# V products between Q's matmuls, and a first part of Wo inside the last attention steps

### What does this kernel compute?

```python
def _L0_attn_ref(hidden_states, Wq, Wk, Wv, Wo):
    ...  # q, k, v = hidden_states @ Wq, Wk, Wv; rotary embedding on q, k
    k = jnp.repeat(k, groups, axis=1)
    v = jnp.repeat(v, groups, axis=1)
    scores = jnp.einsum('bhqd,bhkd->bhqk', q, k) / np.sqrt(HEAD_DIM)
    allowed = (j <= i) & (i - j <= SLIDING_WINDOW // 2)
    scores = jnp.where(allowed[None, None], scores, jnp.float32(-1e+30))
    probs = jax.nn.softmax(scores, axis=-1)
    out = jnp.einsum('bhqk,bhkd->bhqd', probs, v)
    out = out.transpose(0, 2, 1, 3).reshape(B, S, NUM_HEADS * HEAD_DIM)
    return out @ Wo

x = x + _L0_attn_ref(_layernorm(x, axis=-1), Wq, Wk, Wv, Wo)
x = x + _L0_ffn_ref(_layernorm(x, axis=-1), ...)   # silu(x Wg) * (x Wu), then Wd
```

### What was edited?

The five fillings of a group alternate between the two banks, and the V products use `pr1`. In the step that holds them they stand between the two halves of the Q matmuls, ahead of the transposes of the step before. VectorE evicts them one step earlier in its own order. In the last 32 steps each step gets 6 matmuls of the first 512 columns of Wo, over heads 0 to 23 (the weight slabs kq 0 to 2); VectorE adds the residual to each of the 8 sums in `x0e`, and the Wo stage starts its first column block with slab kq 3. The ring is refilled behind these slabs only when all 8 sums are done.

```diff
--- before.py
+++ after.py
@@ -80,7 +80,7 @@
 def pt_bank(n):
 
 
-    return (n % 5 + (n % 5 >= 2)) % 2
+    return n % 5 % 2
 
 
 def k_steps(n):
@@ -148,6 +148,7 @@
 
     xo = sb("xo", [128, NHT * TOK], BF16, OFF_A)
     x1 = sb("x1", [128, 8 * H], BF16, OFF_A)
+    x0e = [sb(f"x0e{i}", [128, 512], F32, OFF_A + i * 8 * KB + 6 * KB) for i in range(8)]
     hT = sb("hT", [128, 32 * TOK], BF16, OFF_A)
 
     kT = [sb(f"kT{g}", [128, LTOK], BF16, OFF_SL + (g + 1) * 8 * KB) for g in range(NKV)]
@@ -248,6 +249,9 @@
     v_at = sem("v_at")
 
     x0_ld = [sem(f"x0_ld{i}") for i in range(4)]
+    xe_ld = sem("xe_ld")
+    t_po = sem("t_po")
+    v_po = sem("v_po")
     t_wo = sem("t_wo")
     t_o = sem("t_o")
     v_o = sem("v_o")
@@ -315,15 +319,21 @@
         sync.dma_start(masks[:], mk_in[:]).then_inc(q_ld, 16)
 
 
+        sync.wait_ge(t_q, 2 * NH)
+        for tt in range(8):
+            sync.dma_start(x0e[tt][:], x0s[HALO + tt * 128:HALO + (tt + 1) * 128, 0:512]
+                           ).then_inc(xe_ld, 16)
         sync.wait_ge(v_at, 64)
-        for i in range(-4, 64):
+        for i in range(4):
+            sync.dma_start(x0c[i][:], x0s[HALO + i * 128:HALO + (i + 1) * 128, 512:1024]
+                           ).then_inc(x0_ld[i], 16)
+        for i in range(64):
             oc, tt = i // 8, i % 8
-            if i >= 0:
-                sync.wait_ge(v_o, i + 1)
-                sync.dma_start(scr_x1[tt * 128:(tt + 1) * 128, oc * 512:(oc + 1) * 512],
-                               x1[:, tt * H + oc * 512:tt * H + (oc + 1) * 512]
-                               ).then_inc(x_st if oc < 7 else xl_st[tt], 16)
-            if i + 4 < 64:
+            sync.wait_ge(v_o, i + 1)
+            sync.dma_start(scr_x1[tt * 128:(tt + 1) * 128, oc * 512:(oc + 1) * 512],
+                           x1[:, tt * H + oc * 512:tt * H + (oc + 1) * 512]
+                           ).then_inc(x_st if oc < 7 else xl_st[tt], 16)
+            if 8 <= i and i + 4 < 64:
                 oc, tt = (i + 4) // 8, (i + 4) % 8
                 sync.dma_start(x0c[i % 4][:], x0s[HALO + tt * 128:HALO + (tt + 1) * 128,
                                                   oc * 512:(oc + 1) * 512]
@@ -430,12 +440,12 @@
             b = 5 * s + j
             idx, i = b // 20, b // 4 % 5
             if b % 4 == 0:
-                if i < 2 and idx >= 1:
-                    tensor.wait_ge(a_pe, 5 * (idx - 1) + 4 + i)
-                elif i == 3 and idx >= 1:
+                if i >= 2:
+                    tensor.wait_ge(a_pe, 5 * idx + i - 1)
+                elif idx >= 1 and i == 0:
+                    tensor.wait_ge(a_pe, 5 * idx)
+                elif idx >= 1:
                     tensor.wait_ge(v_at, idx)
-                elif i >= 2:
-                    tensor.wait_ge(a_pe, 5 * idx + (0, 0, 2, 1, 3)[i])
             tensor.matmul(pr[pt_bank(b // 4)][:, b % 4 * 128:(b % 4 + 1) * 128],
                           probs[s % 3][:, j * 128:(j + 1) * 128], diag[s % 4][:],
                           start=True, stop=True).then_inc(t_tb, 1)
@@ -443,13 +453,32 @@
     def attend(tensor, idx):
         g, qt = idx // 8, idx % 8
         tensor.wait_ge(a_pe, 5 * idx + 5)
-        if idx < NAS // 4 - 1:
-            tensor.wait_ge(a_pe, 5 * idx + 6)
         p4 = pT[idx % 2].ap().rearrange("p (h j q) -> p h j q", h=GQ, j=5)
         for j in range(5):
-            mm = tensor.matmul(pr[0][:], vB[g][:, (qt + j) * 128:(qt + j + 1) * 128], p4[:, :, j, :],
+            mm = tensor.matmul(pr[1][:], vB[g][:, (qt + j) * 128:(qt + j + 1) * 128], p4[:, :, j, :],
                                start=(j == 0), stop=(j == 4))
         mm.then_inc(t_pv, 1)
+
+    def wo_part(tensor, u, lo, hi):
+
+        tt = u // 4
+        if u % 4 == 0 and lo == 0:
+            if tt == 0:
+                tensor.wait_ge(v_at, 48)
+                for kq in range(3):
+                    n = NKVS + NH + kq
+                    tensor.wait_ge(w_ld[n % 3], 16 * (n // 3 + 1))
+            if tt < 2:
+                tensor.wait_ge(v_rq, 3 * (2 * NH - 1 + tt))
+            else:
+                tensor.wait_ge(v_po, tt - 1)
+        for i in range(lo, hi):
+            dt = u % 4 * 6 + i
+            mm = tensor.matmul(pq[tt % 2][:], attnT[:, dt * TOK + tt * 128:dt * TOK + (tt + 1) * 128],
+                               w[(NKVS + NH + dt // 8) % 3][:, dt % 8 * 512:(dt % 8 + 1) * 512],
+                               start=(dt == 0), stop=(dt == 23))
+        if u % 4 == 3 and hi == 6:
+            mm.then_inc(t_po, 1)
 
     def x1_transposes(tensor, tt):
         for q in range(4):
@@ -489,30 +518,39 @@
             scores(tensor, s)
             if e < 8 * NH:
                 q_part(tensor, e, 0, 4)
-            if s >= 1:
+            else:
+                wo_part(tensor, e - 8 * NH, 0, 3)
+            if s >= 5 and s % 4 == 1:
+                attend(tensor, s // 4 - 1)
+            elif s >= 1:
                 p_transposes(tensor, s - 1)
             if e < 8 * NH:
                 q_part(tensor, e, 4, 8)
+            else:
+                wo_part(tensor, e - 8 * NH, 3, 6)
             if s >= 5 and s % 4 == 1:
-                attend(tensor, s // 4 - 1)
+                p_transposes(tensor, s - 1)
         p_transposes(tensor, NAS - 1)
         attend(tensor, NAS // 4 - 1)
 
 
         tensor.wait_ge(v_at, 64)
         for oc in range(7):
-            for kq in range(4):
+            for kq in range(3 if oc == 0 else 0, 4):
                 n = NKVS + NH + 4 * oc + kq
                 tensor.wait_ge(w_ld[n % 3], 16 * (n // 3 + 1))
                 for tt in range(8):
                     if kq == 0 and oc >= 1:
                         tensor.wait_ge(v_o, 8 * (oc - 1) + tt + 1)
+                    elif oc == 0 and tt < 2:
+                        tensor.wait_ge(v_po, 7 + tt)
                     for kk in range(8):
                         dt = kq * 8 + kk
                         mm = tensor.matmul(po[tt][:],
                                            attnT[:, dt * TOK + tt * 128:dt * TOK + (tt + 1) * 128],
                                            w[n % 3][:, kk * 512:(kk + 1) * 512],
-                                           start=(dt == 0), stop=(dt == NHT - 1))
+                                           start=(kk == 0 and kq % 4 == (3 if oc == 0 else 0)),
+                                           stop=(dt == NHT - 1))
                     if kq == 3:
                         mm.then_inc(t_o, 1)
                     elif tt == 7:
@@ -668,15 +706,24 @@
         g, qt = idx // 8, idx % 8
         vector.wait_ge(t_pv, idx + 1)
         vector.tensor_copy(attnT3[:, g * GQ:(g + 1) * GQ, qt * 128:(qt + 1) * 128],
-                           pr[0].ap().rearrange("p (h q) -> p h q", h=GQ)).then_inc(v_at, 1)
+                           pr[1].ap().rearrange("p (h q) -> p h q", h=GQ)).then_inc(v_at, 1)
+
+    def wo_evict(vector, tt):
+        vector.wait_ge(t_po, tt + 1)
+        if tt == 0:
+            vector.wait_ge(xe_ld, 128)
+        vector.tensor_tensor(x0e[tt][:], pq[tt % 2][:], x0e[tt][:], ALU.add).then_inc(v_po, 1)
 
     def x1_evict(vector, i):
         oc, tt = i // 8, i % 8
         blk = x1[:, tt * H + oc * 512:tt * H + (oc + 1) * 512]
         vector.wait_ge(t_o, i + 1)
-        vector.wait_ge(x0_ld[i % 4], 16 * (i // 4 + 1))
-        vector.tensor_tensor(blk, po[tt if oc < 7 else tt % 2][:], x0c[i % 4][:],
-                             ALU.add).then_inc(v_o, 1)
+        if oc >= 1:
+            vector.wait_ge(x0_ld[i % 4], 16 * (i // 4 - 1))
+        else:
+            vector.wait_ge(v_po, tt + 1)
+        vector.tensor_tensor(blk, po[tt if oc < 7 else tt % 2][:],
+                             x0c[i % 4][:] if oc >= 1 else x0e[tt][:], ALU.add).then_inc(v_o, 1)
         vector.wait_ge(v_o, i + 1)
         vector.bn_stats(bst2[:, tt * 48 + oc * 6:tt * 48 + oc * 6 + 6], blk).then_inc(v_os, 1)
 
@@ -777,9 +824,13 @@
             k = NPRE // 4 - 1 + s // 4
             if k < 2 * NH:
                 q_rope(vector, k, s % 4)
-            if s >= 6 and s % 4 == 2:
+            if s >= 5 and s % 4 == 1:
                 attn_evict(vector, s // 4 - 1)
+            u = NPRE + s - 8 * NH
+            if u >= 4 and u % 4 == 0:
+                wo_evict(vector, u // 4 - 1)
         diagonal(vector, NAS - 1)
+        wo_evict(vector, 7)
         attn_evict(vector, NAS // 4 - 1)
 
 
@@ -945,8 +996,10 @@
                 continue
             if m >= NKVS + NH:
                 oc, kq = (m - NKVS - NH) // 4, (m - NKVS - NH) % 4
-                if kq < 3:
-                    gpsimd.wait_ge(t_wo, 3 * oc + kq + 1)
+                if kq < 3 and oc == 0:
+                    gpsimd.wait_ge(t_po, 8)
+                elif kq < 3:
+                    gpsimd.wait_ge(t_wo, 3 * oc + kq - 2)
                 else:
                     gpsimd.wait_ge(t_o, 8 * oc + 8)
             elif m >= NKVS:
```

### What does the profiler show before the change?

One profiled execution on the slowest core, in us unless ns is written; L12 is line 12 of the kernel. 1 busy time (PEld: TensorE's weight loads), 2 busy tenths in 40 slices (PEclk: granted clock), 3 DMA queues, 4 the chain that ended last, 5 costly groups with the idle time before them and its releaser, 6 DMA issues.

```text
span 5471.7 us, 65398 instructions; the slowest of 8 cores (5459.4 to 5471.7 us)
## 1 busy us (share of the span) xinstructions
PE 5151.2 (94%) x25504; PEld 2400.8 (44%) x25504; DVE 3333.2 (61%) x2860; ACT 603.5 (11%) x1026; POOL 42.6 (1%) x84
## 2 busy tenths in 40 slices
PE   4999888886899899999999999999999999999999
PEld 2444444443344444444444444444444444444444
DVE  5323555554121476666677777766767777666687
ACT  4101444444100200000000000000000000000000
POOL 0000000000000000000000000000000000000000
PEclk7999999997899999999999999999999999999999
DMA  6333222221367465555568875555557886555598
GB/s 204 62 54 65 39 39 39 39 39 24 77 138 139 105 183 161 162 163 164 164 187 218 218 209 162 164 163 160 162 156 229 238 243 188 160 162 162 176 302 262
DMA packets 192782, 818.19 MB, mean 150 GB/s; under 512 B 51552, under 2 KB 68064, under 8 KB 115936
## 3 DMA queue, kind: packets, MB, share of 16 engines
q1 hardware_dynamic: 124128, 637.82, 40.7%
q0 software_dynamic: 11520, 83.89, 9.8%
q10 hardware_dynamic: 56832, 92.29, 5.2%
HBM read 830.70 MB, written 58.72 MB: 163 GB/s over the span
## 4 chain that ended last, share of the span: by engine, by line
PE 89%; issue 4%; ACT 3%; DVE 3%; DMA 1%; ACTq 0%; DVEq 0%; SPq 0%
PE pp L564 43%; PE pp L583 22%; PE po L512 7%; PE pkv L381 6%; PE pq L406 6%; PE pr L450 2%; PE pr L439 1%; DVE nmx L775 1%; ACT pT L881 1%; DMA x0st<-x0s 1%; ACT probs L873 1%; PE po L526 1%; PE ps L421 1%; DVE bst L596 1%; PE ps L422 0%
## 5 line engine op out<-in xcount | busy, mean ns | idle before, releaser
L564 PE MATMUL pp<-x2nT,wb 128*128 128x512 bf16 x10976 | 2369.5, 379 | 0.0
L564 PEld LDWEIGHTS pp<-x2nT,wb 128*128 128x128 bf16 x10976 | 1074.0, 98 | 1295.0
L583 PE MATMUL pp<-hT,wb 128*128 128x512 bf16 x5504 | 1188.4, 379 | 0.0
L734 DVE TENSOR_TENSOR wb<-qf,szg 128x2048 bf16<-128x2048 f32 x344 | 788.6, 2292 | 314.1 <-PE pp L564 280.7
L583 PEld LDWEIGHTS pp<-hT,wb 128*128 128x128 bf16 x5504 | 538.6, 98 | 649.4
L726 DVE TENSOR_TENSOR qf<-qw,szg 128x2048 f32<-128x2048 int32 x344 | 785.8, 2284 | 11.5 <-DMA qw<-qgu_in 11.5
L406 PE MATMUL pq<-xo,w 128*128 128x512 bf16 x2048 | 515.2, 379 | 0.0
L913 ACT ACTIVATE sil<-pp,c_zero 128x1024 f32<-128x1024 f32 x86 | 95.8, 1114 | 3136.4 <-PE pp L564 3136.4
L734 DVE TENSOR_TENSOR wb<-qf,szd 128x2048 bf16<-128x2048 f32 (+2 forms) x224 | 399.6, 1796 | 46.4 <-DVE qf L726 32.2
L726 DVE TENSOR_TENSOR qf<-qw,szd 128x2048 f32<-128x2048 int32 (+2 forms) x224 | 398.1, 1789 | 10.5 <-DMA qw<-qd_in 10.2
L512 PE MATMUL po<-w,attnT 128*128 128x512 bf16 x1792 | 389.9, 381 | 1.1 <-DVE attnT L670 1.1
(11 more groups left out here) (70 smaller groups left out, 1804.3 us busy)
## 6 DMA issues: line engine op xcount, KB each, us to landing
qw<-qgu_in SPq DMA_DIRECT2D x344, 1024.0 KB, 6.3
qw<-qd_in SPq DMA_DIRECT2D x160, 1024.0 KB, 10.0
w<-w_in POOLq DMA_DIRECT2D x76, 1024.0 KB, 10.4
scr_y<-yo ACTq DMA_DIRECT2D x64, 512.0 KB, 8.4
yi<-scr_y ACTq DMA_DIRECT2D x64, 512.0 KB, 9.1
x0st<-x0s SPq DMA_DIRECT2D x12, 2048.0 KB, 9.8
szg<-szgu_in SPq DMA_DIRECT2D x86, 256.0 KB, 2.9
x0c<-x0s SPq DMA_DIRECT2D x64, 256.0 KB, 8.7
```

The costliest lines, as they stand in the source:

```text
L564: mm = tensor.matmul(pst[:, hf * 512:(hf + 1) * 512], wb[n % NB][:, k * 128:(k + 1) * 128], x2nT[:, kk * TOK + hf * 512:kk * TOK + (hf + 1 ...
L583: mm = tensor.matmul(pst[:, hf * 512:(hf + 1) * 512], wb[n % NB][:, (k - k0) * 128:(k - k0 + 1) * 128], hT[:, k * TOK + hf * 512:k * TOK + ...
L734: op = vector.tensor_tensor(cv(wb[n % NB], a, b), cv(qf[n % NQ], a, b), s_bc, ALU.mult)
```

### What were the times without the change?

| | |
|---|---|
| median time (fastest) | 5469.1 us (5468.7) |
| profiled execution: its time, span | 5473.2 us, 5471.7 us |
| TensorE busy (matmul) | 5151.2 us, 94% |
| VectorE, ScalarE busy | 3333.2 us (61%), 603.5 us (11%) |
| TensorE busy, clock in 760 to 1000 us (Q and attention) | 195.55 of 240 us, 1.00 |
| TensorE busy, clock in 1260 to 1330 us | 43.98 of 70 us, 0.77 |
| TensorE busy, clock in 1330 to 1400 us (attention alone) | 37.15 of 70 us, 0.57 |
| first Wo matmul starts | 1407.6 us |

### What did the forecast say?

TensorE was taken to bound Q's projection, stopped twice a group by ScalarE's copies. 5469 less 130 us there and 53 us net after Q gave 5286; for new waits sized short, 5295 us, range 5255 to 5350.

### What happened to the run time?

Run time went down by 3.5%.

| | before | after |
|---|---|---|
| undisturbed executions | 5468.7, 5469.1 us | 5280.3, 5283.2 us |
| median of all executions | 5821.2 us | 5315.6 us |
| ratio, undisturbed, with 95% interval | | 0.9646 [0.9596, 0.9696] |
| profiled execution: time, span | 5473.2, 5471.7 us | 5283.2, 5281.5 us |
| TensorE busy | 5151.2 us, 94% | 5135.9 us, 97% |

The kernel became about 188 us faster, 3.4% by the fastest executions, which lies inside the interval of the ratio. The median of all executions also holds slower ones, in which the cores of a die had a lower granted clock; the comparison rests on the others.

What follows compares the result with a forecast made beforehand.

Steps and rivals of the forecast that it cites:

- the sum: Whole kernel: 5469 less 130 us while Q is projected, less 53 us net after Q, gives 5286 us.
- what would be left of the waiting: TensorE while Q is projected: 0.3 us of waiting for ScalarE's copies left in each group of four attention steps.
- new waits sized too short: Whole kernel: allowance for new waits, raising the forecast from 5286 to 5295 us.
- The two new waits, for weight slabs: After Q: third Wo slab, issued when Q ends, 10.3 us; next three, issued after the last part, some 7; together 17.
- the two waits: TensorE, each group: V products sharing pr0 with the next transposes, 1.02 us; two block sets in a row using pr1, 1.62.
- The gain while Q runs: Q projection with attention: 2.3 us gained in each of 56 groups, about 130 us.
- The loop of diagonal, maximum and exponential: Limit close behind TensorE, with the V eviction now in it: 2.52 us a step, 10.1 us a group.
- Wo's first columns: 192 Wo matmuls at 0.216 us each move into the attention after Q, taking 41 us off the Wo stage.
- 88 + 6 + 17 = 111 us: Attention alone after Q: eight groups 88 us, tail 6, new slab waits 17, where 123 us stood.
- The feed-forward part: Feed-forward stages after Wo: claimed untouched by the change.
- The way in which the time could have ended on the other side: V eviction ahead of the next diagonal and slab loads on slow-clocked TensorE give back nearly everything: about 5440 us, not faster.
- The 11 us a group after Q: Attention alone after Q, at a low granted clock: eight groups at about 11 us each make 88 us.

### Why was the prediction right, and which step of it failed?

The main cause is that TensorE no longer stands still for ScalarE's copies of the transposed probabilities while Q is projected. In the kernel before it waited for them twice in each group of four steps, 110.8 us at the transposes and 65.1 us at the V products over 64 groups; after the change 0 and 6.4 us are left, TensorE is busy 573.3 of 580 us instead of 469.7, and the stretch from the first to the last Q matmul fell from 823.4 to 685.2 us (core 5). That is 138.2 of the 196.9 us that this core gained. With the new order and banks alone, no Wo moved, the stretch took 685.0 us and the kernel 5316.6 us; with only the Wo part it stayed at 823.1 us and the kernel took 5435.0 us.

The step that failed is a size in the sum, not the mechanism: what would be left of the waiting. The sum took 2.3 us a group off where the group shown stood 2.64 us, so it left 0.3 us in each of 56 groups, 17 us in all, and added 9 us for new waits sized too short. Neither came. TensorE stood 7.9 us in the whole stretch of Q, 1.2 of them at the V products, where it had stood 145.3 us; so this stretch gained 138.2 us and not 130. The two new waits, for weight slabs, came to 15.9 us where the sum already had 17, so the 9 us were not used. A further 5.9 us on this core came where the sum had nothing, before the first Q matmul (3.0) and from the last Wo block on (2.9); their cause is open.

Point by point, for a forecast of 5295 us and 5280.3 us measured, a gain of 174 us forecast and 188 us measured:

- That the two waits come from who shares a bank with whom held. With the old pattern of banks put back alone the wait at the transposes returned as 106.8 us and the kernel took 5388.3 us. With the V products put back alone behind the next group's transposes, their wait returned as 56.1 us and the kernel took 5374.4 us. The Trainium skill, page "PSUM — Partial Sum Buffer", section "Summary: rules for kernel authors", advises to target a different bank when PSUM, which holds these banks, is read while a matmul runs. The traces agree: where two fillings in a row used one bank, TensorE stood 1.62 us in the group shown; where they alternate, it does not wait there.
- The gain while Q runs was 138.2 / 56 = 2.47 us a group where 2.3 were taken. The 176 us of both waits over 64 groups also hold the 8 groups after Q; in the stretch of Q they were 91.8 + 52.7 = 144.5 us, or 2.58 us a group. Of the 6.4 us left at the V products, 5.2 fall after Q.
- The loop of diagonal, maximum and exponential on VectorE and ScalarE was feared to set the pace next, at 2.52 us a step or 10.1 us a group. It lies below what TensorE needs while Q runs: the V products of two successive groups shown are 652.09 - 640.61 = 11.48 us apart, and TensorE is 98.8% busy. The V eviction in that loop costs nothing there as long as the V products come early. Made late, it does: VectorE then stood 2.35 us before it and the transposes waited for the diagonal behind it.
- Wo's first columns: 41 us off the Wo stage forecast, 42.2 measured. The price was sized at 88 + 6 + 17 = 111 us for the attention alone; it took 112.7. The two slab waits in it were put at 17 us and came to 12.1 + 3.8 = 15.9 us.
- The feed-forward part was taken as untouched: it and the last Wo block changed by 2.9 us of 3674.3.

The way in which the time could have ended on the other side, with the V eviction and the slab loads giving nearly all back (5440 us), did not come: the slab waits are 15.9 us, and the eviction is hidden while Q runs.

One point was right by luck. The 11 us a group after Q were argued from the loop alone, with no term for TensorE's clock, and they came (11.14 us from one group's V products to the next's) only with the Wo matmuls there. With the order changed but no Wo matmuls in these last 32 steps the group shown took 12.55 us and the stretch 107.1 us, not the 88 + 6 = 94 of the sum, with TensorE busy 33.80 of 61 us at a mean granted clock of 0.64. With them the stretch took 96.8 us outside the slab waits, with TensorE busy 51.53 of 61 us at 0.99. So the moved matmuls do not only leave their own stage, they also shorten the one that they enter by some 10 us. The rows tie most of that to the clock: the five V products of a group, on which the next maximum and exponential wait, take 1.24 us with the Wo matmuls and 2.29 us without. The clock was not changed by itself.

### What carries over to other kernels?

When an odd number of fillings goes round two banks, look for the place where two in a row use the same one. Count every use of a bank: here the V products in `pr1` are the sixth of a group, after fillings 0, 1, 0, 1, 0, so that the next group begins with `pr0` and no bank comes twice. Where one does, the wait is the whole copy and what its engine does ahead of it, here an exponential of 0.79 us and a copy of 0.59 us, and not the rest of a copy. Put a consumer that waits for a copy behind work that does not, and let it take the bank that is free next; change order and bank pattern together, as each alone brought 44 or 54 us here and both 138. Work that fills an engine's last idle steps should have its inputs there before: 15.9 us went into weight slabs whose loads could not start earlier.

### What did the runs show that was not expected?

The halves of the reorder brought more together (137.9 us) than one by one (43.5 and 53.9 us). Why is open. One wait is not simply taken up by the other: with the old bank pattern alone put back, the transposes waited 92.1 us in the stretch of Q, as in the kernel before (91.8). In the run with late V products their eviction stood ahead of the next diagonal and two fillings of `pr0` followed each other, and both are part of its price.

A stretch of attention with TensorE busy 33.80 of 61 us had a granted clock of 0.64, while one busy 51.53 of 61 us had 0.99; the same V products took 2.29 us in the first and 1.24 us in the second.

The three slabs issued together after the last Wo part took up to 23.8 us to land, against 10.3 us in the kernel before; only the first of them was waited for, 3.8 us. The slab issued when Q ends took 11.8 us beside eight residual loads of 256 KB each that are issued at the same time, against 7.9 to 9.1 us for the slabs loaded while Q runs. Whether issuing the residual loads earlier would shorten the wait of 12.1 us was not tried.
